# Third head's loads moved from ScalarE's queue to SyncE's, 47 tiles instead of 48 in the second expert layer, and the square root of the last group of four tiles taken in its turn

## The edit

Four edits. The twelve transfers for head 2 (six for queries, six for keys), with the wait on the first query parts in front of them, leave ScalarE's stream and stand in SP's, right behind the key loads of head 1 and ahead of block 0's `place_maxima`. `NT` is no longer rounded up to a multiple of 16: it is (2·2048 + 127·16) // 128 = 47, the most tiles that 4096 pairs can fill. The groups become eleven of four (tiles 0 to 43), then 44 and 45, then 46. The root of group 10 stands at n = 45, two tiles after its last, like the others; its finish stands in VectorE's loop at n = 46, behind `take_output(45)`. `te_cmp` is cut from the same memory for any `NT`.

```diff
-NT = 16 * -(-((2 * N + (P - 1) * E1) // P) // 16)
-GROUPS = [*(range(i, i + 4) for i in range(0, NT - 4, 4)), range(NT - 4, NT - 2), range(NT - 2, NT - 1),
-          range(NT - 1, NT)]
+NT = (2 * N + (P - 1) * E1) // P
+GROUPS = [*(range(i, i + 4) for i in range(0, NT - 3, 4)), range(NT - 3, NT - 1), range(NT - 1, NT)]
...
-        te_cmp = hN[:, 0:NT * E1 // P, :].rearrange("p a b -> p (a b)").rearrange("p (t e) -> p t e", e=E1)
+        te_cmp = hN[:, :, :].rearrange("p a b -> p (a b)")[:, 0:NT * E1].rearrange("p (t e) -> p t e", e=E1)
...
             load_keys(sp, 1, 0)
             load_keys(sp, 1, 1)
+            sp.wait_ge(q0_parts_out, 16 * PARTS)
+            load_queries(sp, 2, q2_in)
+            load_keys(sp, 2, 0)
+            load_keys(sp, 2, 1)
...
-            act.wait_ge(q0_parts_out, 16 * PARTS)
-            load_queries(act, 2, q2_in)
-            load_keys(act, 2, 0)
-            load_keys(act, 2, 1)
             for c in range(C):
                 nc.scalar.activation(xcT[:, c * CH:(c + 1) * CH], xcT[:, c * CH:(c + 1) * CH], ACT.Identity,
                                      bias=col("bo")).then_inc(xc_bias, 1)
...
                 for i, group in enumerate(GROUPS):
-                    if n == min(max(group[-1] + 2, NT - 2 if group[-1] >= NT - 6 else 0), NT - 1):
+                    if n == min(group[-1] + 2, NT - 1):
                         roots(i)
...
                 for i, group in enumerate(GROUPS):
-                    if n == group[-1] + 3 and i < len(GROUPS) - 4:
+                    if n == group[-1] + 3 and i < len(GROUPS) - 2:
                         finish_outputs(i)
-            finish_outputs(len(GROUPS) - 4)
             take_output(NT - 1)
-            for i in range(len(GROUPS) - 3, len(GROUPS)):
+            for i in range(len(GROUPS) - 2, len(GROUPS)):
                 finish_outputs(i)
```

## The computation

```python
scores = einsum('bhqd,bhkd->bhqk', q, k) / sqrt(dh)
attn = softmax(scores, axis=-1)
ctx = einsum('bhqk,bhkd->bhqd', attn, v)
```

```python
vals, idx = top_k(softmax(xf @ Wr + br), 2)          # weights: vals / vals.sum()
for ei in range(16):
    y = (silu(xf @ W1[ei]) * (xf @ W3[ei])) @ W2[ei]
    y = (y - mean(y)) * rsqrt(var(y) + EPS) * gamma[ei] + beta[ei]
    out = out + combine[:, ei:ei + 1] * y
```

## Where the time went without the edit

| | us |
|---|---|
| median of three runs | 1244.83 |
| lowest, highest run | 1244.03, 1249.36 |
| the profiled execution | 1246.12 |
| its span | 1244.2 |
| TensorE busy | 1135.2 (91%) |
| VectorE busy | 915.1 (74%) |
| ScalarE busy | 807.4 (65%) |
| GpSimd busy | 357.3 (29%) |

### One profiled run, no edit

How to read it: one execution, slowest core, us unless ns; L and a number is a source line. 1 busy time by engine, 2 the same in 40 slices (tenths; PEclk the granted TensorE clock), 3 DMA queues, 4 the chain that set the end, 5 groups by cost and what they waited for, 6 DMA issues and landing times.

```text
span 1244.2 us, 19532 instructions
## 1 busy us (share of the span) xinstructions
PE 1135.2 (91%) x6442; PEld 478.2 (38%) x6442; DVE 915.1 (74%) x1384; ACT 807.4 (65%) x1497; POOL 357.3 (29%) x867
## 2 busy tenths in 40 slices
PE   5969999999999999999999769999999576899994
PEld 2312222222222222222222354444444252899993
DVE  3769999999999999999999244333333879356665
ACT  2668888898888988898889633333333453155551
POOL 0466653243122531223112010000000014356751
PEclk9869999999999999999999969999999869899995
DMA  3313321032100321002010240000000012377743
GB/s 110 124 39 79 93 67 52 29 97 58 44 28 28 93 61 46 28 28 66 28 44 30 74 177 17 17 10 24 17 17 1 0 35 70 100 229 236 235 137 115
DMA packets 65461, 86.47 MB, mean 69 GB/s; under 512 B 28610, under 2 KB 39882, under 8 KB 65106
## 3 DMA queue, kind: packets, MB, share of 16 engines
q1 hardware_dynamic: 54170, 70.13, 17.9%
q0 software_dynamic: 10272, 13.58, 4.7%
q10 hardware_dynamic: 926, 1.57, 0.4%
HBM read 59.38 MB, written 25.82 MB: 68 GB/s over the span
## 4 chain that ended last, share of the span: by engine, by line
PE 37%; issue 33%; POOL 19%; DVE 7%; DMA 2%; ACT 2%; POOLq 0%; SPq 0%; ACTq 0%; DVEq 0%
PE PS L1595 9%; PE PS L1603 8%; PE PS L1770 7%; POOL neg_m L632 5%; POOL big L445 4%; PE PS L1780 3%; POOL big L463 2%; DVE mx L1051 1%; PE PS L1402 1%; POOL m_cols L637 1%; POOL m_rest L640 1%; POOL m_cols L639 1%; POOL m_rest L638 1%; POOL m_cols L641 1%; PE PS L1501 1%
## 5 line engine op out<-in xcount | busy, mean ns | idle before, releaser
L1051 DVE TENSOR_REDUCE mx<-PS 128x1 f32<-128x1024 f32 x512 | 593.9, 1212 | 26.5 <-PE PS L1474 15.5
L1489 PE MATMUL PS<-big 59*128 59x512 bf16 x1024 | 296.1, 387 | 9.6 <-ACT xn L822 1.9
L1474 PE MATMUL PS<-big 56*128 56x512 bf16 x1024 | 202.9, 386 | 20.3 <-DMA big<-parts_dram 8.4
L822 ACT ACTIVATE ctx_sb<-PS 128x512 f32<-128x512 f32 x344 | 187.9, 606 | 22.5 <-PE PS L1489 22.5
L822 ACT ACTIVATE xn<-PS 128x512 f32<-128x512 f32 x340 | 185.9, 606 | 23.4 <-PE PS L1489 23.4
L822 ACT ACTIVATE xnT<-PS 128x512 f32<-128x512 f32 x340 | 185.8, 606 | 21.0 <-PE PS L1489 21.0
L1489 PEld LDWEIGHTS PS<-big 59*128 59x128 bf16 x1024 | 73.2, 94 | 327.4 <-ACT ctx_sb L822 99.0
L1128 DVE TENSOR_TENSOR ctx_sb<-xcT,PS 128x512 f32<-128x512 f32 x128 | 87.9, 687 | 142.2 <-PE PS L1603 74.4
L862 ACT ACTIVATE xcT<-PS,col_sb 128x512 f32<-128x512 f32 x128 | 87.8, 687 | 140.8 <-PE PS L1595 124.6
L632 POOL TENSOR_SCALAR neg_m<-mx 128x1 f32<-128x1 f32 x256 | 68.6, 286 | 376.9 <-DVE mx L1051 376.9
L1595 PE MATMUL PS<-xnT,w_bufs 128*128 128x512 f32 x256 | 134.6, 609 | 0.2 <-ACT xcT L862 0.2
(11 more groups left out here) (249 smaller groups left out, 1141.6 us busy)
## 6 DMA issues: line engine op xcount, KB each, us to landing
big<-in_w_in SPq DMA_DIRECT2D x48, 512.0 KB, 4.4
o_dram<-o_sum SPq DMA_DIRECT2D x64, 256.0 KB, 2.2
big<-parts_dram POOLq DMA_DIRECT2D x42, 128.0 KB, 4.6
w_bufs<-o_dram SPq DMA_DIRECT2D x4, 1024.0 KB, 5.1
w_bufs<-in_w SPq DMA_DIRECT2D x16, 256.0 KB, 2.6
big<-in_w_out SPq DMA_DIRECT2D x2, 2048.0 KB, 11.4
big<-parts_dram SPq DMA_DIRECT2D x58, 48.0 KB
big<-m_dram SPq DMA_DIRECT2D x128, 3.0 KB
```

Of the source, the lines that this page charges most:

```text
L822: nc.scalar.activation(probs[i % SLOTS][:, r, :], PS[:, SB + n % SLOTS, :], ACT.Exp, scale=DH ** -0.5).then_inc(exp_done, 1)
L1051: v.tensor_reduce(mx[:, b % 2, 2 * u + half:2 * u + half + 1], PS[:, MB + 2 * half:MB + 2 * half + 2, :].rearrange("p b n -> p (b n)"), AX ...
L1474: mm = pe.matmul(PS[:, MB + 2 * half + k, :], q_all[rows_of, h, t * P:(t + 1) * P], k_all[rows_of, h, half * CH:(half + 1) * CH], start=Tr ...
L1489: pe.matmul(PS[:, SB + n % SLOTS, :], k_all[rows_of, h, at:at + P], q_all[rows_of, h, qc * CH:(qc + 1) * CH], start=True, stop=True).then_ ...
```

## Expected

Full attention and tile-loop stages bound the kernel, so gains come at their seams: -5.0 (loads), -4.1 (tail), -0.1 (tables of 47) make -9.2 us, 1235.6 on the median's scale, range 1232.4 to 1240.8.

## On the chip

The edit saved 0.61% of the run time.

The changed kernel took 1238.09 us, the median of 8 runs (1235.38 to 1239.67), against 1245.73 for the kernel before (8 runs, 1244.03 to 1249.36). The ratio is 0.9939, with a 95% interval of 0.9926 to 0.9951: 7.6 us less, between 6.1 and 9.2. Forecast were 9.2 us less, 1235.6, with a range of 1232.4 to 1240.8.

The account below looks back on a forecast made before the run.

Parts of the forecast that it names:

- The loads, -5.0: Attention's start: with head 2's loads on SP, block 1's turn of maxima is late next; step 4 at 81.8, 5.0 us earlier.
- The tile, -2.8: End of the tile loop: one tile fewer brings GpSimd's first scatter of group 10 forward by 2.8 us.
- The eighth scatter, -1.3: Before SP's reading back: seven scatters instead of eight run behind group 10, one taking 1.27 us.
- Rows of 47, 0: Finding the slots: odd-length rows on GpSimd and VectorE cost nothing, 0 taken between 0 and +4.7 us.
- rival C: Slots stage: rows of 47 are slow on GpSimd and VectorE, up to 4.7 + 0.55 us given back; chance 0.07.
- rival B: Attention's start: without the 8.4 us wait, steps 2 and 3 find the 2.4 GHz level, -11.4 us, 1233.4; chance 0.13.
- A: Attention's start: the pause at the turn holds TensorE's 1.2 GHz level two steps longer, -5.3 us, 1239.5; chance 0.15.
- E: Attention: TensorE stays at 1.2 GHz through blocks 1 and 2, making the kernel slower, 1248.9 us; chance 0.04.
- D: Attention's start: block 0's maxima rows or SP's longer issuing hold step 0 until 75, -4.2 us, 1240.6; chance 0.05.

Follow-up runs that it names:

- experiment 3: The changed kernel with GpSimd issuing head 3's six query transfers right behind head 1's, before its gates: 1236.34 us, ratio 0.9932.
- experiment 1: The kernel before with only head 2's twelve loads moved to SP, 48 tiles kept: 1241.21 us, ratio 0.9963.
- Experiment 5: The kernel before, 48 tiles kept, with only the place of group 10's root and normalisation changed: 1245.76 us, ratio 0.9996.
- Experiment 10: The changed kernel with head 3's queries issued early, filler products on TensorE and group 10 as two pairs: 1229.79 us, ratio 0.9883.
- experiment 7: The changed kernel with group 10 taken as two pairs of tiles: 1236.19 us, ratio 0.9919.
- experiments 6: The changed kernel with small filler products on TensorE in steps 6 and 7 and after step 1: 1236.39 us, ratio 0.9934.
- experiment 9: The changed kernel with 12 products of 8 columns added at the start of TensorE's program: 1234.5 us (4 runs), ratio 0.9921.

## Review

### Why the prediction was right, and the term that failed

- **The loads, -5.0:** right in mechanism and size. The turn was last, as said, and GpSimd's issuing held it (experiment 3). 4.2 us in the one pair of profiles, 5.4 between the means, 4.6 by time. Step 4 was forecast at 81.8 and came at 82.7 in the mean: the profile of before had been about 1 us early at this place. In the pair the turn itself moved by 4.84 (78.28 to 73.44). What is missing lies behind it, where step 4 follows the turn after 8.2 to 9.2 us in the nine profiles of experiment 1; that this distance is a fixed one was an approximation.
- **The tile, -2.8:** right. The group's scatters moved by a tile; VectorE had the root in time. Experiment 5 bears out that with 48 tiles the root's new place brings nothing.
- **The eighth scatter, -1.3:** the step that failed. "Behind group 10 seven scatters run instead of eight" was right, 1.27 us each, but that SP follows the last one after the same 2.3 us was taken over from one row. With a tile's instructions less, TensorE's stream crosses the border of a block just then, and the packet delays a piece of the last scatter by 0.7 us; SP came 1.3 later. -4.1 for the tail should have been -2.8, and the sum -7.9; measured, -7.6. The range held the result because this error is small beside it, not because the landing was understood.
- **Rows of 47, 0:** right, rival C is out. VectorE's product takes 0.42 us on rows that start at an odd element, against 0.41 before. The Trainium skill, "VectorE: DVE Perf Modes", section on mode 2×_1P, asks for a 4-byte start; the Trainium skill, "Vector Engine (DVE) Microarchitecture Reference", section 5.1, reports that this makes no difference. The trace bears out the second.
- **The clock:** rival B asked that the end of the 8.4 us wait bring the upper level back. It did not: step 2 still ran its products in 0.61. Nor had that wait brought it down. In the kernel before, the level fell ahead of it, during products with waits of 0.5 to 0.7 us between them; the wait of 8.40 us begins at 66.89, and the granted clock is 0.50 from 66 to 70 us (the row of the kernel before below). Nor did A's or E's longer stay show: the level was back at step 4 in every profile. Only experiment 10, where TensorE waits no more than 0.53 us at a time between steps 6 and 4, held the upper level; from the turn to step 4 that is worth 2.0 us against experiment 3, and 1.5 to 2.5 against the nine.

```profile
66.28 0.61 PE L1474 MATMUL PS<-big 56*128 56x512 bf16 x2 [0.55 <-DVE mx L1051]
```

- **D** is out: TensorE starts at 67.69.

What stays open: the profiles give more than the times, 11.0 us between the two spans (1244.2 and 1233.2). In the timeline the first two tiles' hidden products take 5.2 us with 48 tiles (three profiles) and 3.8 with 47 (in eight of nine, experiment 7 being the other). Here the kernel before, then the changed one:

```profile
1072.54 5.20 PE L1770 MATMUL PS<-w_bufs,big 128*128 128x128 f32 x32
```

```profile
1066.06 3.80 PE L1768 MATMUL PS<-w_bufs,big 128*128 128x128 f32 x32
```

That is TensorE's level once more (granted clock 0.50 from 1072.5 to 1075.5 before, 1.00 from 1066 to 1069 after), and it isn't in the forecast; why it differs isn't known. If the 1.4 us were there in every run, the sum would be -9.3, beyond the interval's -9.2. The timed runs have no rows, so this wasn't settled.

### What to carry to other kernels

When a wait is taken away, look for who is late next on each engine behind it: here the gain was set by GpSimd's issuing and not by the loads moved, and it could be read off in advance. A latency at the end of a chain (here from a scatter to its reader) is not a constant of the operation: look in the DMA view at what else lands there, instructions among it, before taking it over. Two measures against the same loss can be worth more together than apart: here the fillers lost TensorE's upper level again after a wait of 1.86 us, the early turn alone left steps 0 to 3 at the lower one, and only both together held it. That is one kernel's profile and no rule.

### What was not expected of the hardware

Code loading can be on the critical path without any engine waiting for code. TensorE's program arrives in 52 packets of 16 KB (0.85 MB on queue q8 in every kernel here); that this queue is TensorE's is read off experiments 6 and 9, where only TensorE's program grew and the packet moved. One packet, over the same time as a 64 KB scatter, made 4 KB of it start 0.7 us late and its reader 1.3 us late. TensorE itself lost nothing: its 32 products at that time take 13.86 us, as in experiment 9, where the packet comes earlier. That it holds up the sixteenth part of the scatter that shares a DMA engine with it is an inference from the 4 KB and from the table of experiment 9; no view names the engine. The Trainium skill, "Runtime: NRT & Kernel Launch", section on instruction fetch mechanics, says that code is refilled in blocks of 16 KiB by the sequencer's own queue, mostly hidden. The sizes agree with the rows; hidden it was for TensorE, not for the scatter.
